# Expert layers: second half's indices and gathers three units ahead, unit 7's scatter between the gathers of units 8 and 9

## What was changed

In the second half, the slot read, the indices and the gather of a unit come three units ahead of its use instead of two. At its beginning unit 8 reads the slots of two units (10 before its hidden products, 11 after them), and unit 9 gathers for two units (11 and 12). Unit 7's scatter is issued between the gathers of units 8 and 9, where it stood behind both.

```diff
--- before.py
+++ after.py
@@ -1986,7 +1986,7 @@
             facts_area = bank[3][:, HALF - NMH * 8:HALF]
             last_turn = (first.EARLY - 1, NE)
             y_ps = [ap.rearrange("p (m d) -> p m d", d=D) for ap in (bank[2][:, 0:2 * D], misc[:, 0:2 * D])]
-            reads_to = lambda n: min(n + 3, UNITS)
+            reads_to = lambda n: min(n + 4, UNITS)
             ylT_ps = bank[3][:, 0:4 * NE].rearrange("p (h e b) -> p h e b", h=2, b=2)
             yl_ps = [bank[3][:, (1 + h) * P:(2 + h) * P] for h in two]
             tile_bank = (wide[0][:, 0:HALF], wide[0][:, HALF:2 * HALF])
@@ -2090,17 +2090,23 @@
                             gather(n + 4)
                         elif n == NE - 1:
                             gather(NE)
+                        elif n == NE:
+                            gather(NE + 2)
+                        elif n == NE + 1:
+                            gather(NE + 3)
+                            gather(NE + 4)
+                        elif NE + 1 < n < UNITS - 3:
+                            gather(n + 3)
+                        scatter(n)
+                        if n == NE - 1:
                             gather(NE + 1)
-                        elif NE <= n < UNITS - 2:
-                            gather(n + 2)
-                        scatter(n)
 
                 @block.tensor
                 def _(e):
                     def read_slots(n):
                         if n == NE:
                             e.wait_ge(half[1].known, PRIME + 1)
-                        if n == LASTS[-1] + 3:
+                        if n == LASTS[-1] + 4:
                             e.wait_ge(s_ylT, PRIME + 2)
                         first.read(e, n, facts_area)
 
@@ -2191,10 +2197,14 @@
                         if n == NE:
                             turn_last(1)
                         turn(n)
-                        if n < UNITS - 2:
-                            read_slots(n + 2)
+                        if n == NE:
+                            read_slots(NE + 2)
+                        elif n < UNITS - 3:
+                            read_slots(n + 3)
                         for k in range(KH):
                             hidden(n, k)
+                        if n == NE:
+                            read_slots(NE + 3)
                         if n == LASTS[-1] + 1:
                             for of in two:
                                 turn_out(of)
@@ -2367,10 +2377,13 @@
                     index(NE + 1)
                     pick(NE + 2)
                     for n in range(NE, UNITS):
-                        if n < UNITS - 2:
-                            index(n + 2)
+                        if n == NE:
+                            index(NE + 2)
+                            pick(NE + 3)
                         if n < UNITS - 3:
-                            pick(n + 3)
+                            index(n + 3)
+                        if n < UNITS - 4:
+                            pick(n + 4)
                         if n == LASTS[-1] + 1:
                             for of in two:
                                 blocks(of)
```

## What the kernel has to compute

```python
def _L0_ffn_ref(x, router_w, w1, b1, w2, b2):
    capacity = max(1, int(Sz * CAP_FACTOR / E) + 1)          # 257
    scores = jax.nn.softmax(jnp.einsum('bsd,ed->bse', x, router_w), axis=-1)
    gate_vals, sel_idx = jax.lax.top_k(jnp.swapaxes(scores, 1, 2), capacity)
    tokens = x[b_idx, sel_idx]
    h = jax.nn.gelu(jnp.einsum('becd,edh->bech', tokens, w1) + b1[None, :, None, :], approximate=False)
    y = jnp.einsum('bech,ehd->becd', h, w2) + b2[None, :, None, :]
    return jnp.zeros_like(x).at[b_idx, sel_idx].add(y * gate_vals[..., None])
...
x = x + _L0_attn_a_ref(_layernorm(x), ...)
x = x + _L0_ffn_ref(_layernorm(x), ...)
x = x + _L0_attn_b_ref(_layernorm(x), ...)
x = x + _L0_ffn_ref(_layernorm(x), ...)
```

## Baseline

| | |
|---|---|
| time, median of 3 runs | 1896.56 us (1888.56 to 1901.72) |
| profiled execution: own time / span | 1897.27 us / 1895.5 us |
| mean granted TensorE clock | 0.934 of full |
| busy, whole span | TensorE 1714.6 us (90%), VectorE 1394.3 (74%), ScalarE 1150.7 (61%), GpSimd 626.4 (33%) |
| scatter, L2077 | 128 issues, 202.0 us, mean 1578 ns, 64.7 us idle before them |
| hidden products, L2134 (w1b) | 224, 127.8 us, mean 697 ns |
| first scatter / last scatter starts | 720.9 us / 1877.0 us |

### Profiler output for the unedited kernel

How to read it: one execution, slowest core, us unless ns; L and a number is a source line. 1 busy time by engine, 2 the same in 40 slices (tenths; PEclk the granted TensorE clock), 3 DMA queues, 4 the chain that set the end, 5 groups by cost and what they waited for, 6 DMA issues and landing times. The chain is left out here.

```text
span 1895.5 us, 40871 instructions
## 1 busy us (share of the span) xinstructions
PE 1714.6 (90%) x15061; PEld 899.3 (47%) x15061; DVE 1394.3 (74%) x3096; ACT 1150.7 (61%) x2320; POOL 626.4 (33%) x937
## 2 busy tenths in 40 slices
PE   5689999999999989799569999999999999978895
PEld 2356666666666556576322222222233333356662
DVE  6667766767778847632579999999989999657431
ACT  3436666666666554232337999999988888633231
POOL 2312212222211248687440000001510343257784
PEclk9779999999999989888778999999999999779997
DMA  5642762741663016232230000000020000053334
GB/s 170 172 73 43 131 112 46 133 93 25 120 121 82 3 40 144 32 63 39 66 147 8 32 20 19 19 28 26 19 63 19 30 19 2 15 151 37 61 42 88
DMA packets 108007, 120.97 MB, mean 64 GB/s; under 512 B 14360, under 2 KB 72960, under 8 KB 107808
## 3 DMA queue, kind: packets, MB, share of 16 engines
q1 hardware_dynamic: 82784, 100.16, 22.4%
q0 software_dynamic: 24192, 17.38, 6.7%
q10 hardware_dynamic: 832, 0.81, 0.2%
HBM read 81.71 MB, written 35.65 MB: 62 GB/s over the span
## 5 line engine op out<-in xcount | busy, mean ns | idle before, releaser
L1297 DVE TENSOR_REDUCE mx<-wide 128x2 f32<-128x1024 f32 x512 | 597.9, 1219 | 21.1 <-PE wide L1184 13.5
L1340 ACT ACTIVATE pT<-bank 128x512 f32<-128x512 f32 x1024 | 556.1, 596 | 82.9 <-PE bank L1177 69.2
L909 ACT ACTIVATE pT<-bank 128x512 f32<-128x512 f32 (+3 forms) x768 | 343.8, 490 | 249.0 <-PE bank L753 240.3
L1177 PE MATMUL bank<-q_st,k_st 51*128 51x512 bf16 x1024 | 332.1, 393 | 10.4 <-ACT pT L1340 2.7
L869 DVE TENSOR_REDUCE mx<-wide 128x1 f32<-128x640 f32 (+3 forms) x256 | 256.7, 1021 | 98.3 <-PE wide L768 86.6
L1193 PE MATMUL bank<-pT,vst 128*32 128x256 f32 x4096 | 328.2, 399 | 0.1
L1184 PE MATMUL wide<-k_st,q_st 48*128 48x512 bf16 x1024 | 310.8, 398 | 17.0 <-DVE mx L1297 14.1
L753 PE MATMUL bank<-q_st,k_st 122*128 122x512 f32 (+3 forms) x768 | 297.6, 397 | 6.6 <-ACT pT L909 4.7
L760 PE MATMUL wide<-k_st,q_st 120*128 120x512 f32 (+3 forms) x768 | 270.7, 370 | 14.7 <-PEq L357 6.0
L2077 POOL DMA_INDIRECT acc_rows<-yg,idx x128 | 202.0, 1578 | 64.7 <-issue 34.7
L950 POOL TENSOR_SCALAR_AFFINE_SELECT pT<-pT 128x512 f32<-128x512 f32 x128 | 81.4, 636 | 341.7 <-ACT pT L909 341.7
(11 more groups left out here) (360 smaller groups left out, 2130.9 us busy)
## 6 DMA issues: line engine op xcount, KB each, us to landing
q_st<-rope_split SPq DMA_DIRECT2D x60, 256.0 KB
k_st<-rope_split SPq DMA_DIRECT2D x60, 256.0 KB
qk_split<-parts SPq DMA_DIRECT2D x8, 1024.0 KB
q_st<-qk_split SPq DMA_DIRECT2D x96, 64.0 KB
k_st<-qk_split SPq DMA_DIRECT2D x96, 64.0 KB
qk_parts<-parts SPq DMA_DIRECT2D x8, 768.0 KB, 4.4
acc_rows<-x_sb SPq DMA_DIRECT2D x4, 1024.0 KB, 9.4
x_sb<-acc_rows SPq DMA_DIRECT2D x8, 512.0 KB, 4.0
```

What stands on the lines that cost most here:

```text
L909: e.activation(pT[:, u % NPB, q0:HALF], bank[place_of[u]][:, q0:HALF], ACT.Exp, scale=scale).then_inc(s_p, 1)
L1177: e.matmul(bank[place_of[u]][:, :], k_st[at][64 * r:64 * r + KROW, jj, kc * P:(kc + 1) * P], q_st[at][64 * r:64 * r + KROW, jj, J * HALF:( ...
L1297: e.tensor_reduce(mx[G % 2][:, kh, pair:GH:2, c], wide[w % 2][:, :].rearrange("p (r k) -> p r k", r=2), AX.X, ALU.max).then_inc(s_sf, 1)
L1340: e.activation(pT[:, u % NPB, :], bank[place_of[u]][:, :], ACT.Exp, scale=scale).then_inc(s_p, 1)
```

## Forecast, written ahead of the run

TensorE was taken to bound the second half of both expert layers; GpSimd's changes added nothing and unit 13's idle 2 x 0.7 = 1.4 us at most, giving likeliest 1897.5 us, between 1889 and 1904, mostly the spread of earlier runs.

## Timing with the edit

New time over old: 1.0034, so close to no change.

The changed kernel takes 1903.47 us (median of 27 runs, 1894.48 to 1906.48), the kernel before 1896.24 us (27 runs, 1887.98 to 1901.72). The ratio is 1.0034, with a 95% interval of 1.0023 to 1.0044: by the ratio, the change costs about 6.5 us, between 4.4 and 8.3; the two medians themselves differ by 7.2 us.

A forecast was written before the change was run, and what follows sets the result against it.

The forecast's parts named there:

- TensorE sets the pace, GpSimd has slack.: Second half of both expert layers: TensorE almost without a gap; GpSimd, about 12.7 us a unit, runs ahead, last scatter idling 4.61 us.
- Filling GpSimd's idle 2.63 us gains nothing.: GpSimd's wait for unit 9's indices, 4.83 us in the first layer, is off the path; idle moves before its last scatters.
- The scatter ahead of unit 9's gather could make it late.: Gather issue ends near 1780 instead of 1775 us; if lag reaches a scatter's length per layer, 1912 us; given little weight.
- Unit 13, left without a slot read, shows 0.7 us of idle time: On TensorE, without a read between turn and first hidden product, idle shows while ScalarE copies turned rows: 0.7 us per layer.
- the sum is at most 1.4 us: Unit 13's added idle, 2 x 0.7 us over both layers, little returned in unit 8: 1.4 us at most, under 0.1%.

## Afterwards

### Why the prediction was right and where its sum was not

The change made the kernel about 6.5 us slower (ratio 1.0034, 1.0023 to 1.0044; the medians are 1903.47 and 1896.24 us). The main cause is the lead of three units: with the lead alone the kernel took 1901.34 us, ratio 1.0034; with the scatter's move alone 1893.09 us, ratio 0.9994. The lead acts in two ways, an added wait and a granted clock that is lower over more of TensorE's products, and the prediction had the smaller one, the wait.

- *TensorE sets the pace, GpSimd has slack.* Right. From unit 9's turn on, TensorE waits 5.0 us in a layer's second half after the change and 4.3 us before it, and only for ScalarE. The last scatter still idles 4.61 us.
- *Filling GpSimd's idle 2.63 us gains nothing.* Right: with that move alone the ratio was 0.9994 (0.9976 to 1.0013). The idle time shows up again before the last scatters, as forecast, though more of it: in the second layer the scatters of units 13 and 14 wait 2.71 and 6.06 us instead of 0.30 and 1.36 us.
- *The scatter ahead of unit 9's gather could make it late.* It did not: no turn of units 9 to 15 waited for its gather in either trace of the changed kernel.
- *Unit 13, left without a slot read, shows 0.7 us of idle time; in all at most 1.4 us over two layers.* The mechanism was right: the idle time is 0.69 us. It stands where unit 13's read stood, so that unit keeps its length, and what is added is the read of about 0.8 us in unit 8. With dense products put into units 8 to 14, which kept the granted clock up from unit 9 on, the second half of layer 1 became 0.75 us longer by the change; that would be 1.5 us over two layers. In layer 2 it became 4.0 us longer, all of it in unit 8, which ran at a lower clock there.
- *Therefore the sum is at most 1.4 us.* This is the step that failed. It took TensorE's instructions at fixed durations. But the eight hidden products of a unit take 3.95 us when the granted clock is full over them and 5.4 to 5.6 us when part of them falls to the half level, and a unit is then 13.8 instead of 12.36 us long. Unit 11's read makes unit 8 about 0.8 us longer and shifts the units that follow. In eight layers traced with such a longer unit 8 (the changed kernel twice, the lead alone, the kernel before with 32 idle reads put there) units 10 and 11 were long 16 times in 16, unit 9 never, and of units 9 to 15 five in every layer. In four layers without it (the kernel before, and the scatter's move alone) units 9 to 11 were long 4 times in 12, and units 9 to 15 15 times in 28: six in one layer, three in each of the others. That is 1.25 long units more in a layer, 1.8 us, or 3.6 us in two layers; with the direct 1.5 us it makes 5.1 of the 6.5 us.

The stretches as wholes say where the loss stands. From unit 10's read to the last bias product these four layers took 103.6 to 107.5 us, 104.9 us on average; the six layers with the lead (the changed kernel twice, the lead alone) took 107.3 to 110.5 us, 108.0 us on average. That is 3.1 us a layer and 6.2 us in two, so the loss lies in the second halves of the expert layers, as far as so few traces tell.

The runs point the same way. The mean granted clock was 0.9329 in 12 runs of the changed kernel and 0.9365 in the 35 runs of the kernel before beside them, whose mean times differ by 7.5 us. Two runs of the changed kernel, 1894.0 us at 0.940 and 1906.66 us at 0.929, put 0.001 of clock at about 1.15 us, so by this estimate the clock stands for about 4.1 of the 7.5 us.

Not settled: the rest of the 6.5 us, and how much time the longer unit 8 costs by itself. A candidate for the rest is unit 8, which (from unit 10's read to unit 9's turn) was 17.0 us long in one layer of the changed kernel against 13.0 and 13.1 us in the kernel before, its hidden products at a lower clock; but with the scatter's move alone it was long once, too (14.3 us). The kernel before with 32 idle reads in unit 8 showed the same long units, and its ratio was 1.0016 (0.9998 to 1.0033), which reaches from no loss to that of the change. Giving unit 8's length back by leaving out a quarter of each sum of its second products brought the changed kernel's ratio to 1.0016 (0.9999 to 1.0032), a gain of which 1.9 us is the work left out. Starting the lead at unit 12 left 1.0023 (1.0011 to 1.0034), so part of the loss may come from units 12 to 15. Neither of these two placements was shown to keep the time of before. Why a shift of 0.8 us makes units 10 and 11 long, and not others, stays open.

The predicted 1897.5 us was low by 6 us. That the time lay in the range, 1889 to 1904 us, was luck: the range had been drawn for the spread of runs, and the sum held nothing for the larger part of the loss.

### What to carry to other kernels

Where TensorE is the pace and the granted clock falls in some turns of a loop, moving even 0.8 us of work on it can cost more than its duration, since other products may run at the lower clock: here five units of seven were long in a layer instead of 3.75 on average, 1.8 us. Before summing instructions at their durations, look whether the same group has two durations in the trace; here 3.95 and 5.4 us stood side by side in the two layers of the kernel before. And before lengthening a lead, look for the wait that it would remove: here TensorE had no wait for a gather to give back.

### What the runs showed of the hardware

- The granted clock fell while TensorE was busy without a gap: after 7.20 of 7.20 us busy with 128x128 and 128x4 products, at 1.00, the turn, read and hidden products behind them show 0.75, with 0.50 over 3 us of the hidden products. In the kernel before the same 7.20 us were followed by 1.00. Sixteen dense products of 128 x 512 a unit, put among the small ones, kept the clock at 0.98 over the second half of layer 1 instead of 0.89.
- Those dense products added about 29.5 us to the kernel before (1923.84 against 1894.32 us), though the hidden products of three to six units a layer, 5.3 to 5.6 us in the trace without them, took 3.95 us with them: holding the clock up this way cost more than it gave.
- The code at the end of the attention layer, which the change leaves alone, ran from 1625 to 1660 us at a granted clock of 0.69 in the trace of the kernel before, and at 0.89 and 0.66 in two traces of the changed kernel. Those two executions of one kernel lay 12.7 us apart, at mean clocks of 0.940 and 0.929. A single pair of traces would have shown this change as 3 us faster.
